# Last attention's keys: the fourth part of the stacks placed by four DMAs, the third part placed wholly ahead of the attention

### What does this kernel compute?

```python
x = x + _L2_ffn_ref(_layernorm(x), ...)      # expert choice: each of 8 experts takes its 128 best tokens
x = x + _L3_xattn_ref(_layernorm(x), ctx_1024, ctx_1024, ...)

def _L2_ffn_ref(...):
    G_t, idx_t = jax.lax.top_k(Sm.T, k)
    tokens = xf[idx]
    mid = silu(einsum('keh,ehf->kef', tokens, Wu) + bu)
    out = einsum('kef,efh->keh', mid, W_down) + b_down
    y = zeros_like(xf).at[idx].add(G[..., None] * out)

def _L3_xattn_ref(query, key, value, ...):
    K = (key @ Wk.T + bk)                     # 16 heads of 8 columns
    attn = softmax(einsum('bhqd,bhkd->bhqk', Q, K) * SCALE / temperature)
    out = einsum('bhqk,bhkd->bhqd', attn, V)
```

### What does the change do?

The token parts and their rest move from part 3 of the stack's room to the free end of `w2`'s room, beside the expert choice's first weights. Part 3 thus keeps the zeros and the rows of the attention before. Once that attention has taken its last scores, four DMAs overwrite the rows of part 3 with the last layer's keys, one for each 32 rows; each brings 8 rows of 16 KB. TensorE waits for them (`k3_placed`) ahead of each block's scores. ScalarE places part 2 alone, for all eight blocks ahead of the attention, and nothing in the attention.

```diff
@@ -219,8 +219,6 @@
         slot_row = id_rep[:, 2, :, :].rearrange("p a f -> p (a f)").bitcast(BF16)[:, 0:P]
         selT = places[:, 0, :].bitcast(BF16).rearrange("p (g b t) -> p g b t", g=NG, b=B)
         picks = places[:, 2, :].bitcast(BF16).rearrange("p (e b t) -> p e b t", e=E, b=B)
-        x_parts = places[:, 3, 0:2 * B * P].bitcast(BF16)[:, 0:3 * B * XP].rearrange("p (i n) -> p i n", i=3)
-        x_rest = places[:, 3, 2 * B * P:2 * B * P + B * XP]
         y_first = pt_sb[:, :, :, :].rearrange("p a j k -> p (a j k)").bitcast(BF16)\
             .rearrange("p (i e d) -> p i e d", i=2, e=E)
         y_last = oT_sb[:, :, :].rearrange("p g q -> p (g q)").bitcast(BF16).rearrange("p (e d) -> p e d", e=E)
@@ -265,6 +263,9 @@
         gsum = sb("gsum", [P, 2, 3])
         gT = sb("gT", [E, 2, P])
         wu2 = early[:, 0:NEG * F2].rearrange("p (g f) -> p g f", g=NEG)
+        beside = early[:, NEG * F2:NC * E * D]
+        x_rest = beside[:, 0:B * XP]
+        x_parts = beside[:, B * XP:B * XP + 3 * B * XP // 2].bitcast(BF16).rearrange("p (i n) -> p i n", i=3)
         wd2 = w1[0:FC2, :, :].rearrange("p e f -> p (e f)")[:, 0:NC2 * E * D]\
             .rearrange("p (c e d) -> p c e d", c=NC2, e=E)
         xgT = xnT[:, :, :].rearrange("p a d -> p (a d)"), xr[:, :, :].rearrange("p a d -> p (a d)")
@@ -352,7 +353,7 @@
         up_ps, up_ready = sem("up_ps"), sem("up_ready")
         down_ps = sem("down_ps")
         back_ps = sem("back_ps")
-        k3_first = sem("k3_first")
+        k3_first, k3_placed = sem("k3_first"), sem("k3_placed")
         dve_own, act_own, pool_own = sem("dve_own"), sem("act_own"), sem("pool_own")
         stored = sem("stored")
 
@@ -529,6 +530,13 @@
             sp.dma_start(wd2[FROWS2[-1]:FROWS2[-1] + 1, NC2 - 1, :, :].rearrange("o e d -> o (e d)"),
                          a["L2_ffn_b_down"].rearrange("(o e) d -> o (e d)", o=1)).then_inc(ld_ec, 16)
 
+            sp.wait_ge(s["s_ps"], of("attn2", "s_ps", B - 1, NG))
+            for part in range(NPART):
+                lo = GW * part + DK * (GH - 1)
+                source = key_parts[2, part % 2, :, :].rearrange("(g j d) t -> j d g t", g=NG, j=GH)
+                sp.dma_start(k_st[lo:lo + DK, GH - 1, :, :, :].rearrange("p g b k -> p g (b k)").bitcast(F32),
+                             source[GH - 1]).then_inc(k3_placed, 16)
+
             sp.wait_ge(up_ps, NEG)
             for e in range(E):
                 sp.dma_start(w2[:, e, :, :], a["L3_ffn_W2"][e].rearrange("(c p) d -> p c d", p=P)).then_inc(ld_moe3, 16)
@@ -861,6 +869,7 @@
 
                         pe.wait_ge(k1_half[b // HB], 16 * PLACES)
                     if ph == "attn3":
+                        pe.wait_ge(k3_placed, 16 * NPART)
                         pe.wait_ge(k_masked, b + 1)
                         pe.wait_ge(k3_first, b + 1)
                 if ph == "attn0" and (b, g) == (0, 1):
@@ -1476,13 +1485,13 @@
                 for j in range(j0, j1):
                     ins = act.activation(k_st[:, j, :, bass.ds(b, 1), :].rearrange("p g b k -> p (g b) k"),
                                          k_part[:, :, bass.ds(b * P, P)], ACT.Copy, scale=head_mask[:, j:j + 1])
-                if j1 == GH:
+                if j1 == GH - 1:
                     ins.then_inc(k_masked, 1)
 
             def place_rest(b):
                 act.wait_ge(gathered_ps, E)
                 act.wait_ge(selT_ps, 2 * E)
-                place_keys(b, 2, GH)
+                place_keys(b, 2, GH - 1)
 
             def evacuate_keys(b, bk):
                 act.wait_ge(k_ps, b + 1)
@@ -1605,8 +1614,6 @@
                             act.copy(onT[:, p, :], R_BANK[:, 0:P]).then_inc(s["onT"], 1)
                         if ph == "attn3" and isinstance(b, int) and (b, g) == (B + 1, 1):
                             moe_exponents("moe3", 0, 0)
-                        if g in (1, 3) and ph == "attn3" and isinstance(b, int) and b < 2:
-                            place_rest(HB + 2 * b + g // 2)
 
                 if not begun:
                     begin_attention(ph)
@@ -1820,7 +1827,7 @@
                         silu(g)
                         copy_turned(EGRP * g + 1)
                 weigh_outputs(NEG - 1)
-                for b in range(HB):
+                for b in range(B):
                     place_rest(b)
                 begin_attention("attn3")
 
```

### What did one profiled run look like?

One profiled execution on the slowest core, in us unless ns is written; L12 is line 12 of the kernel. 1 busy time (PEld: TensorE's weight loads), 2 busy tenths in 40 slices (PEclk: granted clock), 3 DMA queues, 4 the chain that ended last, 5 costly groups with the idle time before them and its releaser, 6 DMA issues. The chain is left out here.

```text
span 757.1 us, 16017 instructions
## 1 busy us (share of the span) xinstructions
PE 601.2 (79%) x5147; PEld 491.9 (65%) x5150; DVE 579.2 (77%) x2623; ACT 507.5 (67%) x1102; POOL 297.5 (39%) x383
## 2 busy tenths in 40 slices
PE   6599777799898777767777553636987999999998
PEld 5466533566697666656666432426885667999998
DVE  8979899788618999999999999677457884333332
ACT  7478645698556888888888622212849887877785
POOL 7644101554035767767677665120024430000000
PEclk9789989899999999999999955556999999999999
DMA  4232364821300000000000210000060000000000
GB/s 140 33 47 14 82 208 95 226 51 32 57 1 3 0 1 2 1 2 2 1 1 2 65 41 8 0 0 1 3 223 1 1 3 1 6 5 8 6 5 8
DMA packets 37154, 26.20 MB, mean 35 GB/s; under 512 B 11286, under 2 KB 30798, under 8 KB 37071
## 3 DMA queue, kind: packets, MB, share of 16 engines
q1 hardware_dynamic: 37071, 25.18, 13.9%
HBM read 19.92 MB, written 3.67 MB: 31 GB/s over the span
## 5 line engine op out<-in xcount | busy, mean ns | idle before, releaser
L2203 DVE MATCH_REPLACE8 sb_shared<-sb_v,sb_shared 128x128 f32<-128x128 f32 x512 | 135.5, 277 | 0.0
L582 POOL TENSOR_TENSOR sb_rstd<-sb_ve,sb_minus_half 128x1 f32<-128x1 f32 x48 | 27.2, 567 | 220.2 <-DVE sb_ve L1898 207.1
L2197 DVE MAX8 sb_v<-sb_shared 128x8 f32<-128x128 f32 x512 | 110.4, 279 | 0.2 <-ACT sb_shared L1650 0.2
L1126 PE MATMUL bank<-sb_w,sb_hT 128*128 128x128 f32 x512 | 71.1, 283 | 34.6 <-ACT sb_id_rep L1659 33.2
L1126 PEld LDWEIGHTS bank<-sb_w,sb_hT 128*128 128x128 f32 x512 | 64.2, 195 | 39.2 <-ACT sb_hT L1628 38.7
L1755 ACT ACTIVATE sb_k_part<-bank,sb_b_col 128x128 f32<-128x128 f32 x256 | 70.7, 389 | 26.7 <-PE bank L1279 26.6
L2317 DVE SCALAR_TENSOR_TENSOR sb_x_res<-bank,sb_gates,sb_x_res 128x128 f32<-128x128 f32 x64 | 22.4, 351 | 72.2 <-PE bank L1287 72.2
L1565 ACT COPY sb_pt_sb<-bank 128x512 f32<-128x512 f32 x96 | 57.1, 595 | 26.8 <-PE bank L969 25.9
L2061 DVE TENSOR_REDUCE sb_mx<-bank 128x4 f32<-128x512 f32 x96 | 65.5, 682 | 7.6 <-PE bank L870 7.4
L2069 DVE TENSOR_TENSOR sb_p_sb<-bank,sb_mx 128x512 f32<-128x512 f32 x96 | 66.8, 696 | 5.8 <-DVE sb_mx L2061 0.5
L904 PE MATMUL bank<-sb_ctx_tok,sb_w 128*128 128x128 f32 x512 | 69.7, 280 | 0.0
(11 more groups left out here) (334 smaller groups left out, 1401.3 us busy)
## 6 DMA issues: line engine op xcount, KB each, us to landing
sb_w<-in_L_ffn_w SPq DMA_DIRECT2D x16, 256.0 KB, 5.2
sb_k_st<-key_parts SPq DMA_DIRECT2D x64, 64.0 KB
sb_w<-in_L_ffn_W SPq DMA_DIRECT2D x16, 256.0 KB, 4.6
key_parts<-sb_k_part SPq DMA_DIRECT2D x6, 512.0 KB, 6.5
sb_k_part<-key_parts SPq DMA_DIRECT2D x4, 512.0 KB, 8.0
sb_k_st<-sb_k_part SPq DMA_DIRECT2D x48, 32.0 KB
sb_w<-in_L_ffn_W_down SPq DMA_DIRECT2D x2, 456.0 KB
sb_w<-in_L_ffn_W_up SPq DMA_DIRECT2D x1, 682.0 KB
```

Of the source, the lines that this page charges most:

```text
L1126: ins = pe.matmul(Y_BANK[1][:, 0:D], hT[:, e % 2, c, :], w2[:, e, c, :], start=(c == 0), stop=(c == NC - 1))
L2197: found[j] = own.mark(dve.max(v8[:, r, j, rnd, :], src[:, r, j, :]))
L2203: ins = dve.match_replace(sel[:, r, j, :], v8[:, r, j, rnd, :], src[:, r, j, :], TAKEN)
```

### How fast was the old version?

| what | before |
|---|---|
| median of 3 runs | 757.58 us |
| profiled execution | 758.79 us, span 757.1 us |
| mean granted TensorE clock | 0.912 |
| busy share of the span: PE, PEld, DVE, ACT, POOL | 79%, 65%, 77%, 67%, 39% |
| 550 to 560 us: PE, DVE, ACT busy; granted clock | 8.59, 6.19, 5.52 us; 0.83 |
| 570 to 580 us: PE, DVE, ACT busy; granted clock | 7.46, 7.15, 8.81 us; 0.83 |
| 580 to 600 us: PE, DVE, ACT busy; granted clock | 18.43, 15.91, 18.64 us; 1.00 |
| 470 to 520 us: DMA share | 0.00 |

### What did the forecast say?

The prediction took ScalarE to bound the kernel in the last attention's first steps. From 757.6 us it took 2.2 us for two shrinking steps (1.15 + 1.03) and a further 0.1 us, giving 755.3 us, range 753.6 to 757.4.

### What happened to the run time?

The kernel needs nearly the same time, 0.31% less.

| what | before | changed |
|---|---|---|
| first comparison, median (7 executions each) | 757.57 us | 755.00 us |
| ratio, 95% interval | | 0.9969 [0.9955, 0.9982] |
| second comparison, median (35 and 12 executions) | 757.12 us | 756.02 us |
| ratio, 95% interval | | 0.9984 [0.9974, 0.9994] |
| profiled execution, span | 758.79 us, 757.1 us | 754.37 us, 752.6 us |

The kernel became faster in both comparisons, by about 2.6 and 1.1 us.

A forecast was written before the change was run, and what follows sets the result against it.

The forecast's parts named there:

- What bounds the stretch: First steps of the last attention: ScalarE bounds the kernel, its key placing on the chain for 0.51 and 0.56 us.
- The size of the second step: Last attention, step from the query copy at 576.04 us: shrinks from 8.08 to about 6.93 us, giving 1.15 us.
- The third step: Last attention, step from the query copy at 584.12 us: shrinks from 7.96 to about 6.93 us, giving 1.03 us.
- The first step: Last attention, before 576.04 us: gains 0.2 us at most, since the removed activations there mostly fill waits.
- Not all of the ScalarE work was on the path: Last attention: eight key-placing activations removed, 5.4 us in all, of which the shrinking steps give 2.2 us.
- Work ahead of the attention: Key placing ahead of the last attention: not shortened, four blocks times two parts become eight times one, the same eight activations.
- The DMAs: Four added DMAs, 512 KB in all, issued about 100 us ahead of need while the DMA engines idle.
- The strongest way to end slower: Around 570 us: TensorE's lower clock returns for longer, costing some 4 us, ending at 759.4 us; chance of slower 0.06.

### Why was the prediction right, with one term too small?

The prediction gave 755.3 us, in a range of 753.6 to 757.4, from 757.6. Measured were 755.0 us against 757.57 and, in a second comparison, 756.0 us against 757.12; the second lies within 0.2% of the kernel before, which the prediction gave a chance of 0.26. The main cause is the one it named: ScalarE bounds the first steps of the last attention, and eight key-placing activations of 0.6 to 0.7 us left those steps (six of them the two that shrank). In the trace the three first steps shrank from 24.34 to 21.79 us, by 2.55 us. With every other part of the change in place (the four DMAs, the moved token parts) and only ScalarE's placing put back, the kernel took 757.25 us, a ratio to the kernel before of 1.0003 [0.9994, 1.0013], and the second and third step were 8.07 and 7.98 us long again.

- **What bounds the stretch.** It was read from two things: the query copies of ScalarE, 8.08 and 7.96 us apart in the steps with placing and 6.93 us in the one without, and the placing itself on the chain of waits, for 0.51 and 0.56 us. This held. After the change the distances were 6.65 and 6.93 us, and the placing was gone from the chain. The two pieces on the chain add up to only 1.07 us; ScalarE's exponentials and copies, which the placing pushed back, stood on the chain under their own names: with the placing, ScalarE made up 6.9 us of the chain in these two steps, after the change 2.1 us. To take the length of a step with the work less that of a step without it counts both.
- **The size of the second step.** The prediction let it shrink to the length of a later step, 6.93 us, which gives 1.15 us. It shrank to 6.65 us and gave 1.43, 0.28 more. The pipeline is still filling there: ScalarE's copy `sb_onT` of 0.26 us, which each steady step has, is missing, so that the steady step was too long a yardstick. The third step gave 1.03 us, as said.
- **The first step.** It was given at most 0.2 us, because its two placings fill a wait; it gave 0.09, but in two executions in which TensorE's clock was at 1.2 GHz near 572 us, for 3.4 us each. With the placings put back, in an execution in which the clock happened to be full there, it took 6.88 us, no more than a steady step; the 1.3 to 1.4 us above that, in the profiles of before and after, go with the lower clock. What leaving them out gives at full clock no run shows. In that execution the placings ended 0.2 us after the turned weights for ScalarE's next copy were done (572.40 and 572.18 us), and ScalarE had no wait from there to the end of the step; an estimate from these rows is again 0.2 us.
- **Not all of the ScalarE work was on the path.** The removed activations were put at 5.4 us, and only 2.2 us of gain were taken from them. ScalarE's busy time fell by 4.3 us over the whole kernel in one profile and by 4.9 in another, as a pair counted at 1.35 us overlaps with what follows: the next copy begins 1.22 us after the pair does. With one placing instead of two in each of the four places, the two steps grew by only 0.40 and 0.35 us over the changed kernel's, and with two by 1.42 and 1.05 us: the first part of the work goes in part into gaps, the second part costs nearly its whole time. The Trainium skill, in "ScalarE: Activation LUTs", section "What ACT_TABLE_LOAD costs", states that back-to-back activations overlap by about 93 ns; here eight of 0.72 us each ran in 5.00 us, 0.61 us apart, an overlap of 0.11 us, near to that.
- **Work ahead of the attention.** The prediction said that the eight placings there stay and cost nothing. They took 5.00 us, and ScalarE then waited for TensorE's first turned block: 2.87 us in the changed kernel, 4.18 us in the kernel before, whose lower clock at 551 us made TensorE late. With only four of them and that same lower clock it waited 6.65 us, and nothing came earlier. The room is limited, though: with all sixteen placings there and no DMAs, the steps of the attention were as short as after the change (6.63 and 6.94 us), but ScalarE was late for the first block, and the first query copy came 1.08 us later. That kernel took 757.01 us (ratio 0.9993 [0.9982, 1.0004]). By the trace and by executions of equal mean clock, the mere move is thus worth 1.3 us, about half, and the DMAs make the relief worth the whole; by the medians alone the move isn't told from no gain.
- **The DMAs.** They were to cost nothing, 100 us ahead of need in an idle stretch. They were issued at 461 us, the DMA engines were all but idle from 470 us on (a share of 0.01, then 0.00), and the first scores come at 564 us. No wait for them shows, and the kernel that had the DMAs and ScalarE's placing as before took the time of the kernel before.
- **The strongest way to end slower.** It was that TensorE's lower clock returns for longer near 570 us. It did not: it stood at 1.2 GHz there for 3.4 us before and for 3.4 us after, at 571.8 and at 570.0 us. The forecast priced a longer stay at 4 us; what such stretches cost here is 1.3 us at 551 us and 1.3 to 1.4 us near 572 us. The clock was the right thing to fear: executions of one kernel with mean clocks of 0.912 and 0.916 differ by as much as the change gives. The profiled spans differ by 4.5 us, of which 1.89 us were gained ahead of the attention, with the clock up at 522 instead of 524 us and not down at 551 us. A kernel with all parts of the change but ScalarE's relief had the rise at 524 us, one with half of the relief had the rise at 524 us and the fall at 551 us, and a kernel without DMAs and without the moved room had the rise at 522 us and no fall, so that neither goes with those parts. The Trainium skill, in "TensorE: Matmul & The Clock Gate", section "What's actually happening", says that the point at which the clock rises varies, by 0.5 us to either side. The runs agree that it varies, and here by more: in kernels that run the same instructions up to 550 us the rise came between 522 and 523 us or between 524 and 525 us.

How large is the gain, 2.6 or 1.1 us? Executions with the same mean granted clock answer it: at 0.916 the kernel before took 756.70 us and the changed one 754.10, at 0.912 they took 758.95 and 756.43. That is 2.60 and 2.52 us, the same as the 2.55 us of the three steps. At 0.914 it was 1.76 us, from 13 and 5 executions; weighted by the changed kernel's executions the three make 2.35 us. In the second comparison half of the changed kernel's executions, and only a seventh of the other's, had the clock of 0.912; so it showed less, 1.1 us by medians and 1.8 by means. That the mix of clocks is the whole reason was not tested by itself, and what decides in which pattern an execution falls was not found out.

### What carries over to other kernels?

Find what one engine's extra work costs in a pipelined loop by the distance between the same instruction in steps with and without it, not by its busy time or its own piece of the chain; where the loop is filling, compare with a step at the same stage. Work moved ahead of a loop is free only up to the engine's wait there, 2.87 us here at full clock; what doesn't fit can go to idle DMA engines if the data lie ready in DRAM and the other rows keep their zeros. For changes of a few microseconds, put executions of equal granted clock beside each other before believing a difference of medians.

### What was not expected of the hardware?

- One kernel's executions on one chip fell into groups by TensorE's mean granted clock, 0.912 to 0.916, with 758.95 and 756.70 us on average for the kernel before: 2.25 us between executions of one program.
- The lower level of 0.50 (1.2 GHz) came back for 3.1 to 3.4 us amid dense work: at 551 us, where TensorE was without matmuls for 1.41 us, in two of the six profiles, and not in the four others with the same wait. Near 572 us four turning matmuls took about 1.05 us with it and 0.60 us without, and the first step 8.21 and 8.30 us with it and 6.88 without.
